# Layer 0's product table goes from SBUF to SBUF, quad by quad, instead of through DRAM

## The chip, the cores and the metric

One core of one Trainium2 chip runs the whole program. The metric is device time in microseconds (us) of one execution; a profile of one execution of the kernel before stands beside three timed runs of it.

## What is computed

Two message passing layers over a graph of 6,250 nodes (160 features each) and 100,000 edges sorted by target node. Layer 0, which the change touches, is this (`_split` cuts 64 scalars and 32 vectors of 3; the edge has 8 and 8):

```python
s1 = einsum('ea,eb,abc->ec', xs, es, W1); s2 = einsum('eai,ebi,abc->ec', xv, ev, W2)
v1 = einsum('ea,ebi,abc->eci', xs, ev, W3); v2 = einsum('eai,eb,abc->eci', xv, es, W4)
tp = concat(s1 + s2, v1 + v2)              # each term scaled; 160 columns
messages = tp @ Wm + bm
agg = segment_sum(messages, row)           # row is src, the gathered node is dst
x = layernorm(2 * x + concat(x, agg) @ Wu + bu)
```

Layer 1 follows with another edge network on the result. Both layers read the same edge list.

## The kernel before

The program has a front phase (`front_phase`), the rest of layer 0 (`layer0`), the edges of layer 1 (`layer1_edges`) and its end (`layer1_nodes`). Each has a fast path for edge lists that fit its tables and a slow one; with these inputs only fast paths run.

**The product table.** For a node and each of the 32 edge channels, the front phase makes the 160 products with the weights, so a node has a row of 32 x 160 numbers (`NB`, `D`). It works by blocks of 128 nodes, 49 of them. TensorE multiplies a block's features by the weights in six units (`unit`, L492 to L496), ScalarE copies each unit from PSUM into one of two tiles `g` of 128 nodes x 32 x 160 (`take_unit`, L591 to L598). Four neighbouring nodes are a *quad*: 4 x 32 = 128 rows of 160 numbers, which is what a matmul over 128 partitions wants. So the table has to turn from "a node in a partition" to "a node and a channel in a partition".

**The way over DRAM.** ScalarE issues one store of the whole `g` tile, 2,560 KB, to `products` in DRAM (L602), and then two loads, of 16 quads each, 1,280 KB, into a ring of five such units in SBUF (`quad_ring`; `load_unit`, L610). When a unit falls on place 0 of the ring, its first three quads are loaded a second time behind the ring's end (L612), so that a window of four quads may cross it.

**The use of the ring.** Edges go in 784 tiles of 128, by pairs of tiles and batches of four; 49 chunks have 16 tiles (8 pairs, 4 batches) each. `expand` (L540, L545) adds up a pair's products with seven matmuls a tile out of the ring; before a chunk's first and fifth pair it waits for the next unit, `u = 2i + 2` and `2i + 3` for chunk i. VectorE builds what these matmuls are multiplied by (`build`, L807, L810), out of edge features that SyncE loads (`load_batch`, L420, L421) and ScalarE spreads to four places (`spread_features`, L620). ScalarE copies each pair's sums to a ring of messages (`copy_pair`, L629, L631), GpSimd scatters them to DRAM (L459).

**The order of the work.** Each engine's program is written out by hand. ScalarE goes pair by pair: `copy_pair` of a pair, then, in the first six pairs of chunk i, one unit of block i + 3. TensorE does the same with `expand`, and `unit` behind it. SyncE goes batch by batch: `load_batch` four to seven batches ahead, which waits until VectorE has built the batch whose place it takes; once a chunk it also loads the node features of a block (`load_x`, L410 to L413), clears a piece of DRAM (L424) and loads some weights (L445). A DMA that an engine issues stands in that engine's one DMA queue.

Of the kernel before, what the change touches and what calls it, by code (L numbers as in the profile page):

```python
# [6 lines left out]
F32 = mybir.dt.float32  # L7
# [6 lines left out]
P = 128  # L14
# [39 lines left out]
NB = 32  # L54
# [92 lines left out]
def build_program(nc, t, out):  # L147
    ctx = ExitStack()
    with ctx:
# [48 lines left out]
        v.src_col = sb("src_col", [P, TILES])  # L198
        v.dst_col = sb("dst_col", [P, TILES])
        v.src_int = sb("src_int", [P, TILES], I32)  # L200
        v.dst_int = sb("dst_int", [P, TILES], I32)
# [21 lines left out]
def front_phase(nc, t, v):  # L223

    with ExitStack() as local:
# [14 lines left out]
        RING = 5  # L240
# [12 lines left out]
        tile_first = v.src_col[:].bitcast(I32)  # L253
# [3 lines left out]
        message = sb("message", [P, TILE_RING, RW])  # L257
        slots_now = [sb(f"slots_now{g}", [P, SET], I32) for g in range(SLOT_SETS)]
# [37 lines left out]
        g_out = [sem(f"g_out{k}") for k in range(2)]  # L296
# [17 lines left out]

        with nc.Block() as block:

            @block.sync
            def _(sp):
                sp.dma_start(v.src_int[:], t["src_cols"]).then_inc(first_loads, 16)
# [43 lines left out]
            def _(dve):  # L363
# [13 lines left out]
                dve.tensor_scalar(bucket_int, v.src_int[:], 7, None, ALU.logical_shift_right).then_inc(apart, 1)  # L377
                dve.tensor_scalar(local_int, v.src_int[:], P - 1, None, ALU.bitwise_and).then_inc(apart, 1)
                for weight, k in ((wa[0:S, :], K1), (wa[S:P, :], K2), (wb[0:S, :], K3), (wb[S:P, :], K4)):
# [9 lines left out]
                      (v.dst_int[:], t["dst_cols"]), (v.a_col[:], t["a_cols"]),  # L389
# [11 lines left out]
        with nc.Block() as block:  # L401

            @block.sync
            def _(sp):
# [66 lines left out]
            def _(pe):  # L471
# [47 lines left out]
                def expand(i, k):  # L519
                    pair = i * (CHUNK // 2) + k  # L520
                    batch, bank_now = pair // 2, p_pair[pair % len(p_pair)]
                    if pair == 0:
                        pe.wait_ge(tables_out, 48)
                        load_words(0)
                        for u in range(2):
                            pe.wait_ge(quads_in[u], 32 if u == 0 else 16)
                    if k % 4 == 0:
                        u = i * 2 + k // 4 + 2
                        if u < UNITS:
                            pe.wait_ge(quads_in[u % RING], (u // RING + 1) * (32 if u % RING == 0 else 16))  # L530
# [49 lines left out]
            def _(act):  # L580
                def take_unit(b, j):
# [4 lines left out]
                    if j == 0 and b >= 2:  # L586
                        act.wait_ge(g_out[b % 2], b // 2 * 16)
# [12 lines left out]
                    if j == PARTS6 - 1:  # L600
                        act.wait_ge(units_taken, n + 1)
                        act.dma_start(v.products[b * P:b * P + P, :], into[:].rearrange("p b d -> p (b d)")).then_inc(g_out[b % 2], 16)  # L602

                def load_unit(u):
                    if u >= UNITS:
                        return
                    b, at = u // 2, u % RING * UNIT
# [15 lines left out]
                def copy_pair(i, k):  # L623
# [10 lines left out]
                    if k % 4 == 3:  # L634
                        load_unit(i * 2 + k // 4 + 4)
# [5 lines left out]
                for b in range(LEAD):  # L641
                    for j in range(PARTS6):
                        take_unit(b, j)
                    if b:
                        load_unit(2 * b - 2)
                        load_unit(2 * b - 1)
# [6 lines left out]
            def _(dve):  # L653
# [72 lines left out]
                def weights():  # L726
                    dve.wait_ge(loaded, 16 * len(late_loads))
                    dve.tensor_copy(v.src_col[:], v.src_int[:])
                    dve.tensor_copy(v.dst_col[:], v.dst_int[:])
# [84 lines left out]
                side = {STARTS_AT: block_bases, STARTS_AT + 1: misfits, len(late_loads) + 3: weights, len(late_loads) + 5: weight_parts}  # L814
# [9 lines left out]
                dve.memset(message[:, :, D:MW], 1.0).then_inc(ones_set, 1)  # L824
# [4 lines left out]
                settle_places(0)  # L829
                tally(1)  # L830
# [37 lines left out]
def layer0(nc, t, v):  # L868
# [6 lines left out]
    with ExitStack() as local:  # L875
# [44 lines left out]
        zeroed, cleared, quads_before = v.quads_in[3], v.quads_in[4], 16 * 19  # L920
# [16 lines left out]
        sums_full = v.sem("n_sums_full", local)  # L937
        h_full = v.sem("n_h_full", local)
# [15 lines left out]
        with nc.Block() as block:  # L954
# [37 lines left out]
            def slow_sync(sp):  # L992
                sp.wait_ge(zeroed, quads_before + 1)
                for r in range(COPIES):
# [16 lines left out]
            def slow_gpsimd(pool):  # L1011
                pool.wait_ge(cleared, quads_before + 16 * 3 * COPIES)
                pool.sem_inc(scatter_done, U)
# [123 lines left out]
            def slow_vector(dve):  # L1137
                dve.memset(flat[:, 0:17 * MW], 0.0).then_inc(zeroed, 1)
                dve.memset(msg[:, :, D:MW], 1.0).then_inc(ones_set, 1)
                dve.wait_ge(ones_set, 2)  # L1140
                dve.sem_inc(messages, 2)
                with dve.Fori(0, TILES // U) as i:
                    for k in range(U):
# [3 lines left out]
                        dve.tensor_copy(source_idx[k][:], v.dst_int[:, bass.ds(tile, 1)]).then_inc(idx_ready, 1)  # L1147
                        dve.wait_ge(edges_in[k], i * 32 + edges_before + 32)
                        chain.link(dve.tensor_scalar(same[:, k, :], targets[:, k, :], v.src_col[:, bass.ds(tile, 1)], None, ALU.is_equal))
                        chain.link(dve.tensor_tensor(scratch[:, k, :], same[:, k, :], v.dump_before[:], ALU.mult))  # L1150
                        chain.link(dve.tensor_reduce(dup[:, k:k + 1], scratch[:, k, :], AX.X, ALU.max))
                        chain.step(dve.tensor_tensor(target_idx[k][:], dup[:, k:k + 1], v.src_col[:, bass.ds(tile, 1)], ALU.max))
# [70 lines left out]
            def slow_tensor(pe):  # L1223
                pe.sem_inc(sums_ready, U)
# [65 lines left out]
            def slow_scalar(act):  # L1290
                with act.Fori(0, TILES // U) as i:
# [12 lines left out]
def layer1_edges(nc, t, v, out):  # L1304
# [6 lines left out]
    with ExitStack() as local:  # L1311
# [51 lines left out]
        end_dve = v.sem("end_dve", local)  # L1363
        edges_in = [v.sem(f"e_edges_in{k}", local) for k in range(U)]
# [6 lines left out]
        placed = v.sem("e_placed", local)  # L1371
        short_in = v.sem("e_short_in", local)
# [51 lines left out]
        with nc.Block() as block:  # L1424
# [40 lines left out]
            def slow_sync(sp):  # L1465
                sp.wait_ge(zeroed, 1)
# [150 lines left out]
            def slow_vector(dve):  # L1617
                dve.memset(msg[:], 0.0).then_inc(zeroed, 1)
                dve.wait_ge(cleared, CLEARS)
                dve.sem_inc(parts_dve, 2)  # L1620

                def prepare(i, k):
# [5 lines left out]
                    chain.link(dve.tensor_scalar(same[:, k, :], targets[:, k, :], v.dst_col[:, bass.ds(tile, 1)], None, ALU.is_equal))  # L1628
                    dve.tensor_copy(source_idx[k][:], v.src_int[:, bass.ds(tile, 1)]).then_inc(idx_ready, 1)
                    chain.link(dve.tensor_tensor_reduce(out=scratch[:, k, :], in0=same[:, k, :], in1=v.dump_before[:], scale=1.0, scalar=0.0,  # L1630
                                                        op0=ALU.mult, op1=ALU.max, accum_out=dup[:, k:k + 1]))
                    chain.step(dve.tensor_tensor(target_idx[k][:], dup[:, k:k + 1], v.dst_col[:, bass.ds(tile, 1)], ALU.max))
# [386 lines left out]
```

## Time and profile before

| | us |
|---|---|
| three runs | 2669.48, 2676.08, 2672.76; median 2672.76 |
| the profiled execution: its time / span of its trace | 2677.71 / 2675.9 |
| front phase, expanding: first to last matmul of L540 and L545 | 67.5 to 1243.7 |
| one chunk of 16 tiles in it, (1243.7 - 67.5) / 49 | 24.0 |
| the rest of layer 0, then layer 1 | to 1650, to 2675.9 (about, by the profile's slices) |

The span is cut in the profile into slices and groups of instructions: a group's busy time is the sum of its instructions, its idle time is what the engine stood still just before them, with what ended that. "DMA share" is the mean busy share of the core's 16 DMA engines; "PEclk" the granted TensorE clock as a share of 2.4 GHz. A queue's row tells packets, megabytes and the share of the 16 engines' time that the packets took.

### The profile page before, as it was taken

To read this page: it belongs to the slowest core of one execution; us is meant where nothing else is said; L and a number is where in the kernel's file an instruction comes from. 1 tells how busy PE (TensorE), PEld (TensorE's weight loads), DVE (VectorE), ACT (ScalarE), POOL (GpSimd) and SP (SyncE) were. 2 spreads that over 40 slices of the span, in tenths; PEclk is the share of its full clock that TensorE was granted. 3 is DMA by queue.
4 is the path that set the end of the run, shared out by engine and by line. 5 is a ranking of instruction groups with operands and counts; after the bars stand their busy time and mean duration, and the time that the engine had idled before them with its cause. 6 is when DMAs were issued, how large, how long until landed. Compare 5 with 4: busy or idle time off the path is not lost. (4 is left out here: it accounts for less than half of the span.)

```text
span 2675.9 us, 51473 instructions
## 1 busy us (share of the span) xinstructions
PE 2431.0 (91%) x15408; PEld 2138.7 (80%) x15408; DVE 1886.3 (70%) x5414; ACT 1110.8 (42%) x2570; POOL 1562.3 (58%) x1670
## 2 busy tenths in 40 slices
PE   4999999999999999996999997999999989999997
PEld 1777777777777777775899996888888889888886
DVE  6767776777667767773677775777777777777775
ACT  2665666666666666652122221222222222222222
POOL 0566666666666666666000002777777777777774
PEclk8999999999999999998999997999999999999998
DMA  6799999999988888883788785433333333333332
GB/s 231 257 333 298 311 326 322 316 313 322 298 290 289 290 297 289 287 293 107 272 292 278 268 273 165 107 86 86 86 102 84 87 91 96 85 87 98 88 87 64
DMA packets 416998, 558.64 MB, mean 209 GB/s; under 512 B 73393, under 2 KB 354848, under 8 KB 404133
## 3 DMA queue, kind: packets, MB, share of 16 engines
q10 hardware_dynamic: 217680, 262.22, 29.5%
q0 software_dynamic: 78640, 139.64, 18.3%
q1 hardware_dynamic: 120406, 153.35, 17.9%
q8 instruction: 146, 2.39, 0.4%
q14 instruction: 126, 1.03, 0.1%
HBM read 326.92 MB, written 228.11 MB: 207 GB/s over the span
## 5 line engine op out<-in xcount | busy, mean ns | idle before, releaser
L459 POOL DMA_INDIRECT placed<-message,slots_now x784 | 762.6, 973 | 466.0 <-ACT message L631 280.0
L1494 POOL DMA_INDIRECT f_y<-y_table,b_rec x782 | 759.5, 971 | 252.7 <-issue 179.5
L540 PEld LDWEIGHTS g_bank<-quad_ring,front_work 128*128 128x128 f32 x4704 | 660.5, 191 | 163.7 <-issue 161.2
L540 PE MATMUL g_bank<-quad_ring,front_work 128*128 x4704 | 734.3, 306 | 55.9 <-issue 50.5
L807 DVE SCALAR_TENSOR_TENSOR front_work<-g_bank,quarter_node,front_work 128x512 f32<-128x512 f32 x588 | 404.5, 743 | 135.6 <-issue 56.5
L1688 PE MATMUL e_bank<-f_msg,f_hot 128*126 128x160 f32 x1564 | 350.5, 306 | 34.3 <-DVE f_msg L1573 33.2
L620 ACT COPY front_work<-front_work 32x512 f32<-32x512 f32 x588 | 362.4, 616 | 19.5 <-issue 8.6
L1693 PE MATMUL e_bank<-f_msg,f_hot 128*126 128x160 f32 x1564 | 323.1, 309 | 38.7 <-DVE f_msg L1573 38.2
L1677 PE MATMUL e_bank<-fc,b_hidden 100*128 100x192 f32 x1564 | 322.3, 328 | 0.0
L1570 DVE TENSOR_TENSOR f_msg<-e_bank,f_y 128x256 f32<-128x256 f32 x391 | 164.8, 422 | 219.8 <-issue 192.0
L1774 ACT COPY block_sums<-e_bank 126x320 f32<-126x320 f32 x196 | 83.6, 426 | 554.8 <-PE e_bank L1688 540.5
L1688 PEld LDWEIGHTS e_bank<-f_msg,f_hot 128*126 128x126 f32 x1564 | 256.1, 190 | 56.7 <-issue 55.2
L1693 PEld LDWEIGHTS e_bank<-f_msg,f_hot 128*126 128x126 f32 x1564 | 244.2, 190 | 70.0 <-DVE f_msg L1573 67.9
L631 ACT COPY message<-g_bank 128x320 f32<-128x320 f32 x392 | 167.0, 426 | 300.1 <-PE g_bank L545 300.0
L1171 PE MATMUL z_bank<-big,work 128*128 128x161 f32 x1764 | 255.7, 303 | 30.2 <-DVE work L1086 29.8
L1677 PEld LDWEIGHTS e_bank<-fc,b_hidden 100*128 100x128 f32 x1564 | 269.2, 192 | 5.7
L1171 PEld LDWEIGHTS z_bank<-big,work 128*128 128x128 f32 x1764 | 246.7, 192 | 30.5 <-DVE work L1086 29.9
L1549 DVE SCALAR_TENSOR_TENSOR f_hot<-count_row,b_column,b_rec 128x168 f32<-128x168 f32 x782 | 270.2, 386 | 0.3 <-issue 0.2
L1573 DVE TENSOR_TENSOR f_msg<-e_bank,f_y 128x192 f32<-128x192 f32 x782 | 238.7, 346 | 0.0
L492 PE MATMUL g_bank<-w_first,x_alone 128*128 128x512 f32 x392 | 207.6, 616 | 19.3 <-DMA x_alone<-in_x_t 16.9
L1052 POOL DMA_DIRECT2D length_parts<-work x48 | 25.6, 540 | 338.1 <-ACT work L1266 338.0
L1768 ACT ACTIVATE b_hidden<-e_bank 100x512 f32<-100x512 f32 x196 | 116.9, 596 | 131.4 <-PE e_bank L1668 128.2
(251 smaller groups left out, 3096.6 us busy)
## 6 DMA issues: line engine op xcount, KB each, us to landing
products<-g ACTq DMA_DIRECT2D x49, 2560.0 KB, 9.5
quad_ring<-products ACTq DMA_DIRECT2D x98, 1280.0 KB
big<-placed SPq DMA_DIRECT2D x49, 1458.0 KB, 7.1
b_lengths<-length_parts SPq DMA_DIRECT2D x294, 60.0 KB
placed<-zeros SPq DMA_DIRECT2D x24, 648.0 KB, 5.4
front_work<-in_e_t SPq DMA_DIRECT2D x196, 64.0 KB
placed<-message,slots_now POOLq DMA_INDIRECT x784, 3.4
f_y<-y_table,b_rec POOLq DMA_INDIRECT x782
```

The source lines that it names most:

```text
L459: pool.indirect_dma_start(v.placed[:, :], bass.IndirectOffsetOnAxis(slots_now[tile // SET % SLOT_SETS][:, tile % SET:tile % SET + 1], 0), ...
L492: last = pe.matmul(into[:], xs[j][:], wa[:], start=True, stop=True)
L540: pe.matmul(bank_now[:, n * D:n * D + D], spread[batch % SPREADS][:, j, q * P:q * P + P], ring[:, bass.ds(slot + j, 1), :].rearrange("p a ...
L620: last = act.copy(features[h][32 * n:32 * n + 32, :, :], features[h][0:32, :, :])
L807: dve.scalar_tensor_tensor(spread[batch % SPREADS][:, j, :], p_node[h % 2][:], v.quarter_node[:, j:j + 1], flat, ALU.is_equal, ALU.mult)
L1171: last = pe.matmul(p_agg[k % 2], hot[k % 2][:, j, :], placed_rows[k][:, j, 0:MW], start=(j == 0), stop=(j == ROWS - 1))
L1494: pool.indirect_dma_start(f_y[:, at, :], None, v.y_table[:, :], bass.IndirectOffsetOnAxis(b_rec[d % LOAD_RING][:, b % LOADED, 2 * c + n, 0 ...
L1549: dve.scalar_tensor_tensor(f_hot[:, r, :, :], v.count_row[:, 0:SUB].unsqueeze(1).broadcast_to([P, 4, SUB]), b_column[b % COLUMNS][:, j:j + 1],
L1573: last = dve.tensor_tensor(f_msg[:, r + n, :, S:D].rearrange("p g (i c) -> p g i c", i=3), w[:, n, 128:192].rearrange("p (g c) -> p g c", ...
L1677: last = pe.matmul(p_rad[pair % 3][:, 192 * n:192 * n + 192], b_hidden[b % HIDDEN_RING][:, 2 * c + n, :], v.fc2[:], start=True, stop=True)
L1688: return pe.matmul(p_acc[b % 2][0:3 * SUB, D:MSG], f_hot[:, r, 1:4, :].rearrange("p s n -> p (s n)"), f_msg[:, r, 1, :], start=(c == 0 and ...
L1693: return pe.matmul(p_acc[b % 2][0:3 * SUB, 0:D], f_hot[:, r, 0:3, :].rearrange("p s n -> p (s n)"), f_msg[:, r, 0, :], start=False, stop=F ...
```

## The change

The store to DRAM and the loads from it are gone from ScalarE, with their semaphores `g_out`. SyncE has instead a function `load_quads(u)`: 16 DMAs a unit, each from four partitions of a `g` tile (a quad: 4 x 32 x 160 numbers, 80 KB) straight into 128 partitions of the ring, and three more when the unit falls on place 0. The ring has six units instead of five. A unit waits until its block's `g` tile is full and until the chunk half that last used the unit's place has been expanded. ScalarE may overwrite a `g` tile when the two units out of it have landed. What TensorE and ScalarE compute of the products is as before.

```diff
-        RING = 5
+        RING = 6
...
+        def landed(u):
+
+            return 16 * (u // RING + 1) * (UNIT + (WRAP if u % RING == 0 else 0))
...
+                def load_quads(u):
+                    if u >= UNITS:
+                        return
+                    b, at, into = u // 2, u % RING * UNIT, quads_in[u % RING]
+                    sp.wait_ge(units_taken, b * PARTS6 + PARTS6)
+                    if u >= RING:
+                        sp.wait_ge(expanded, (u - RING + 2) * (CHUNK // 4))
+                    of_quad = lambda n: g[b % 2][4 * (u % 2 * UNIT + n):4 * (u % 2 * UNIT + n) + 4, :, :]
+                    for n in range(UNIT):
+                        sp.dma_start(ring[:, at + n, :], of_quad(n)).then_inc(into, 16)
+                    for n in range(WRAP if u % RING == 0 else 0):
+                        sp.dma_start(ring[:, RING_QUADS + n, :], of_quad(n)).then_inc(into, 16)
+
-                for b in range(2):
+                for b in range(3):
                     load_x(b)
-                load_x(2)
+                for u in range(4):
+                    load_quads(u)
                 sp.wait_ge(tables_out, 32)
                 for batch in range(4):
                     load_batch(batch)
+                load_quads(4)
                 load_x(3)
                 for c in range(CHUNKS):
                     for h in range(4):
...
                         if h == 2 and c + 4 < FAST_BLOCKS:
                             load_x(c + 4)
+                        if h % 2:
+                            load_quads(2 * c + 5 + h // 2)
...
-                            pe.wait_ge(quads_in[u], 32 if u == 0 else 16)
+                            pe.wait_ge(quads_in[u], landed(u))
...
                     if j == 0 and b >= 2:
-                        act.wait_ge(g_out[b % 2], b // 2 * 16)
+                        for u in range(2 * b - 4, 2 * b - 2):
+                            act.wait_ge(quads_in[u % RING], landed(u))
...
-                    if j == PARTS6 - 1:
-                        act.wait_ge(units_taken, n + 1)
-                        act.dma_start(v.products[b * P:b * P + P, :], into[:].rearrange("p b d -> p (b d)")).then_inc(g_out[b % 2], 16)
-
-                def load_unit(u):
...
-                    act.wait_ge(g_out[b % 2], b // 2 * 16 + 16)
-                    quads = v.products.rearrange("(g n) (b c) -> (n b) g c", n=4, b=NB)
-                    act.dma_start(ring[:, at:at + UNIT, :], quads[:, u * UNIT:u * UNIT + UNIT, :]).then_inc(quads_in[u % RING], 16)
-                    if u % RING == 0:
-                        act.dma_start(ring[:, RING_QUADS:, :], quads[:, u * UNIT:u * UNIT + WRAP, :]).then_inc(quads_in[0], 16)
```

To make room, four index tiles (`src_int`, `dst_int`, `src_col`, `dst_col`) are no longer kept in SBUF: the front phase reads the sources out of a work tile, `block_bases` moves ahead of VectorE's loop because its input now lies in the message tile, and two casts fall out of `weights`. The slow paths, which needed the table in DRAM and the index tiles, load and make them themselves; they do not run with these inputs.

The order of the instructions shows two places. The first is SyncE's queue at the start, behind the loads of the first three blocks' features; `g0` and `g1` are the two tiles of products, `id_rows` and `in_e32_t` belong to `load_batch`. Before:

```order
L410 DMA x_alone00<-in_x_t 64x128
L411 DMA x_alone01<-in_x_t 32x128
L412 DMA x_alone02<-in_x_t 32x128
L413 DMA x_alone03<-in_x_t 32x128
L420 DMA id_rows0<-near_rows 1x512
L421 DMA front_work<-in_e32_t 32x512
```

Now:

```order
L413 DMA x_alone03<-in_x_t 32x128
L436 DMA quad_ring<-g0 128x1x160 x16
L438 DMA quad_ring<-g0 128x1x160 x3
L436 DMA quad_ring<-g0 128x1x160 x16
L436 DMA quad_ring<-g1 128x1x160 x32
L420 DMA id_rows0<-near_rows 1x512
L421 DMA front_work<-in_e32_t 32x512
```

The 67 quads of the first four units stand ahead of the first batch of edges. The second place is SyncE's queue in a chunk in the middle of the loop, as it is now; before, the rows of L436 and L438 were not there:

```order
L420 DMA id_rows1<-near_rows 1x512
L421 DMA front_work<-in_e32_t 32x512
L436 DMA quad_ring<-g0 128x1x160 x16
L420 DMA id_rows2<-near_rows 1x512
L421 DMA front_work<-in_e32_t 32x512
L410 DMA x_alone00<-in_x_t 64x128
L411 DMA x_alone01<-in_x_t 32x128
L412 DMA x_alone02<-in_x_t 32x128
L413 DMA x_alone03<-in_x_t 32x128
L420 DMA id_rows3<-near_rows 1x512
L421 DMA front_work<-in_e32_t 32x512
L436 DMA quad_ring<-g1 128x1x160 x16
```

A chunk's queue had 8 DMAs of batches and 4 of node features; 32 to 35 quads have come among them, 16 ahead of the third batch and 16 ahead of the next chunk's first.

## Rows read from the trace of the kernel before

**Rows 1.** The page: busy time by engine, and three of the lines in 40 slices.

```profile
PE 2431.0 (91%) x15408; PEld 2138.7 (80%) x15408; DVE 1886.3 (70%) x5414; ACT 1110.8 (42%) x2570; POOL 1562.3 (58%) x1670
...
PE   4999999999999999996999997999999989999997
...
PEclk8999999999999999998999997999999999999998
DMA  6799999999988888883788785433333333333332
```

**Rows 2.** Windows: length, then busy time of PE, PEld, DVE, ACT, POOL, clock, DMA share, GB/s.

```profile
60.00:1244.00 1184.00, 1121.24 (x6602) 913.64 (x6602) 830.42 (x1862) 736.86 (x1636) 752.38 (x774) 0.99 0.90 296
```

**Rows 3.** Waits from 200 to 1200 us: total us, times, longest.

```profile
PE g_bank L540 <- DMA quad_ring<-products: 3.3, 3, 2.6
```

**Rows 4.** The front's DMA queues from 200 to 1200 us: packets, MB, share of 16 engines; issues.

```profile
q10 hardware_dynamic: 182250, 219.33, 66.1%
q0 software_dynamic: 31518, 54.48, 16.8%
q1 hardware_dynamic: 24259, 27.99, 8.3%
...
quad_ring<-products ACTq DMA_DIRECT2D x83, 1280.0 KB
products<-g ACTq DMA_DIRECT2D x41, 2560.0 KB, 9.5
```

**Rows 5.** SyncE's timeline, issues: start us, us to issue; 128 partitions of 640 bytes each.

```profile
1311.00 0.43 SPq L980 DMA_DIRECT2D own_table<-own  x1
```

**Rows 6.** ScalarE's timeline at an issue behind a large DMA of its own queue.

```profile
582.02 0.37 ACTq L610 DMA_DIRECT2D quad_ring<-products  x1
582.42 8.13 ACTq L612 DMA_DIRECT2D quad_ring<-products  x1
```

**Rows 7.** SyncE's timeline at the last store, 76 rows of 640 bytes.

```profile
2672.59 0.27 SPq L1864 DMA_DIRECT2D out<-grouped  x1
```

**Rows 8.** DMA view of 0.14 us of that store, 2673.85 to 2673.99.

```profile
DMA packets 20, 0.01 MB, mean 91 GB/s; under 512 B 0, under 2 KB 20, under 8 KB 20
```

**Rows 9.** DMA view of its last stretch, 2674.40 to 2674.90.

```profile
DMA packets 18, 0.01 MB, mean 23 GB/s; under 512 B 0, under 2 KB 18, under 8 KB 18
```

**Rows 10.** ScalarE's timeline at the start: last copies of block 0, and its store.

```profile
25.06 0.41 ACT L597 COPY g<-g_bank 128x256 f32<-128x256 f32 x1
25.32 0.43 ACT L598 COPY g<-g_bank 128x256 f32<-128x256 f32 x1
25.78 0.37 ACTq L602 DMA_DIRECT2D products<-g  x1
```

**Rows 11.** SyncE's timeline at the start: the last load of block 2, the first batch.

```profile
26.46 1.38 SPq L413 DMA_DIRECT2D x_alone<-in_x_t  x1
27.94 1.02 SPq L420 DMA_DIRECT2D id_rows<-near_rows  x1
```

**Rows 12.** TensorE's timeline: the first and the last pair that is expanded.

```profile
67.45 3.56 PE L540 MATMUL g_bank<-quad_ring,front_work 128*128 x12 [0.45 <-issue]
...
1243.26 0.43 PE L545 MATMUL g_bank<-quad_ring,front_work 128*128 x2
```

**Rows 13.** DMA issues of the page: a copy of 128 rows of 640 bytes, us to landing.

```profile
y_table<-y SPq DMA_DIRECT2D x49, 80.0 KB, 2.0
```

More of the change, by code:

```diff
@@ L812, in build @@
                     last.then_inc(built, 1)
-                side = {STARTS_AT: block_bases, STARTS_AT + 1: misfits, len(late_loads) + 3: weights, len(late_loads) + 5: weight_parts}
+                side = { STARTS_AT + 1: misfits, len(late_loads) + 3: weights, len(late_loads) + 5: weight_parts}
                 def between(i, h):
@@ L829, in _ @@
                 settle_places(0)
+                block_bases()
+                dve.memset(message[:, :, D:MW], 1.0).then_inc(ones_set, 1)
                 tally(1)
@@ L919, in layer0 @@
         rows_in, scattered, placed_before = v.scattered[U:2 * U], v.scattered[0:U], 16 * CHUNKS
-        zeroed, cleared, quads_before = v.quads_in[3], v.quads_in[4], 16 * 19
+        zeroed, cleared, quads_before = v.quads_in[3], v.quads_in[4], 16 * 16 * 16
+        made = rows[1]
+        x_first, x_rest = work[:, 20 * P:21 * P], work[:, 21 * P:22 * P]
+        wa, wb, wc = work[:, 24 * P:28 * P], work[:, 28 * P:30 * P], work[0:S, 30 * P:36 * P]
+        src_int, dst_int = v.sb("n_src_int", [P, TILES], I32, local), v.sb("n_dst_int", [P, TILES], I32, local)
+        src_col = v.sb("n_src_col", [P, TILES], F32, local)
+        weights_in, weights_ready = v.sem("n_weights_in", local), v.sem("n_weights_ready", local)
+        x_in, table_out = v.sem("n_x_in", local), v.sem("n_table_out", local)
         idx_ready, idx_before = v.ids_spread, BATCHES
@@ L992, in slow_sync @@
             def slow_sync(sp):
+                sp.dma_start(src_int[:], t["src_cols"]).then_inc(weights_in, 16)
+                sp.dma_start(dst_int[:], t["dst_cols"]).then_inc(weights_in, 16)
                 sp.wait_ge(zeroed, quads_before + 1)
+                sp.dma_start(wa[0:S, :], t["w1"]).then_inc(weights_in, 16)
+                sp.dma_start(wb[0:S, :], t["w3"]).then_inc(weights_in, 16)
+                for m in range(2):
+                    sp.dma_start(wa[S + V * m:S + V * m + V, :], t["w2"]).then_inc(weights_in, 16)
+                    sp.dma_start(wb[S + V * m:S + V * m + V, :], t["w4"]).then_inc(weights_in, 16)
+                sp.dma_start(wc[0:V, 0:512], t["w2"]).then_inc(weights_in, 16)
+                sp.dma_start(wc[0:V, 512:768], t["w4"]).then_inc(weights_in, 16)
+                with sp.Fori(0, FAST_BLOCKS) as i:
+                    at = bass.ds(i * P, P)
+                    sp.dma_start(x_first[0:96, :], t["x_t"][0:96, at]).then_inc(x_in, 16)
+                    sp.dma_start(x_rest, t["x_rest_t"][:, at]).then_inc(x_in, 16)
+                    sp.wait_ge(table_taken, i + 1)
+                    sp.sem_inc(passed, 1)
+                    sp.dma_start(v.products[at, :], made.rearrange("p b d -> p (b d)")).then_inc(table_out, 16)
+                    sp.wait_ge(table_out, i * 16 + 16)
+                    sp.sem_inc(passed, 1)
                 for r in range(COPIES):
@@ L1290, in slow_scalar @@
             def slow_scalar(act):
+                with act.Fori(0, FAST_BLOCKS) as i:
+                    act.wait_ge(table_full, i + 1)
+                    for j in range(4):
+                        act.copy(made[:, 8 * j:8 * j + 8, 0:S], bank[j][:].rearrange("p (b c) -> p b c", c=S))
+                    four, five = [bank[k][:].rearrange("p (h b c) -> p h b c", h=2, c=V) for k in (4, 5)]
+                    for c in range(3):
+                        act.copy(made[:, 8 + 8 * c:16 + 8 * c, S + V * c:S + V * c + V], four[:, 0, :, :])
+                    act.copy(made[:, 0:8, S + 2 * V:D], four[:, 1, :, :])
+                    for c in range(2):
+                        last = act.copy(made[:, 0:8, S + V * c:S + V * c + V], five[:, c, :, :])
+                    last.then_inc(table_taken, 1)
                 with act.Fori(0, TILES // U) as i:
```

72 lines of the change are left out of this document (44 added, 28 removed).

## The prediction

> **What bounds the kernel now.** I read the page first. Its slices [rows 1] show TensorE at nine tenths or more nearly everywhere after the first slice, at full clock, and the DMA engines nearly as busy, but only in the front phase, the first 19 slices. That is the phase that the change touches, so the next view is the windows of it: from 60 to 1244 us TensorE is busy 1121 of 1184 us [rows 2]. It stands still for 63 us, 1.3 us a chunk of 24.0 us (49 chunks from 67.5 to 1243.7 us [rows 12]). Third, the waits: of these 63 us TensorE waited for the ring only 3.3 us in the thousand from 200 to 1200 [rows 3]. Fourth, the DMA view of the same thousand: the DMA engines are 91% busy with three queues (66.1 + 16.8 + 8.3%), 66.1% with the table's store and loads, which move 2,560 KB and twice 1,280 KB a block at large sizes [rows 4]. So the table's trip to DRAM is the largest transfer of the phase, and almost wholly hidden behind TensorE. A change of it can give back little: at most the 63 us. It can cost much, if the new trip takes longer than a chunk.
>
> **The change, part by part.** *Removed from ScalarE:* 49 stores and 118 loads. Their issues are short (0.37 us) except the second load of a unit on place 0, which was held up to 8.13 us behind the unit ahead of it [rows 6]. ScalarE has a third of its time free (737 of 1184 us busy [rows 2]), so these stalls were covered, and removing them is worth only what TensorE lost by them, inside the 63 us. I take 0 for it; the ends are 0 and -63 us. *Small edits:* block_bases moves some 3 us ahead of the loop, two casts fall out of weights; both lie beside TensorE's wait for the table or its work. I cost them at nothing; without the cover they are 3 us at the start.
>
> *Added to SyncE:* 98 units of 16 quads and 17 x 3 second copies, 1,619 DMAs. Issuing one of 128 rows of 640 bytes takes SyncE 0.43 us [rows 5]. 33 a chunk make 14 us of the 24.0, beside its 14 DMAs a chunk of now, 6 us at the same price: SyncE could just do it, as long as no issue is held up.
>
> *How long a quad takes.* This is the term that decides, and the trace has no copy like it: it reads four partitions, 20 KB each, and writes 128. The nearest row is the program's last store, 76 rows of 640 bytes, 48 KB [rows 7]. While it is alone, 20 packets of 640 bytes start in 0.14 us, 91 GB/s [rows 8]. Near its end it is 18 packets in 0.50 us, 23 GB/s [rows 9], or 28 ns a packet: one engine alone. 91 is four times 23, so this copy had four of the 16 engines, while the front's large copies keep them 91% busy. 76 rows divide into four lots of 19 and into no larger number of equal lots up to 16. A quad has four rows on its source side. So I take it that four engines carry each quad. The Trainium skill, DMA: Bandwidth & Descriptors, section Why a DMA increments its semaphore by 16 and not by 1, says that a DMA runs on the largest number of engines up to 16 that divides the slowest dimension of both its sides; by it 4 and 128 give four engines, and the sum below stands, where sixteen would give the first rival; the 76 rows on four agree.
>
> Two prices follow. Four engines at the pace of rows 8: 81,920 bytes / 91 GB/s = 0.90 us a quad. One row's worth at a time, at the pace of rows 9: 81,920 / 23 = 3.56 us. What lies between is how far four engines get in each other's way when they read neighbouring rows of the same quad, all quads in one queue in the same order. The store does not settle it: its engines did not finish together, which is why it ends at 23 GB/s. I take the geometric middle, 1.79 us, because both ends of the nearest row's own rate, 91 and 23, were seen in one copy; it is a choice, and both ends stay in the range.
>
> *What of it lies beside other work.* A block has 33 quads on average: 59 us at 1.79. A chunk of TensorE's work is 24.0. So the cover is gone and **the DMA of the quads becomes the bound of the front phase**; even at 0.90 us it is 29.8 us, and the same four engines also carry their part of the other queues (16.8 + 8.3% [rows 4], 6.0 us a chunk). At 1.79 I let those packets pass in the time that the four engines wait for each other.
>
> *The new waits, and what is queued behind them.* In SyncE's queue the third batch of a chunk's edges stands behind the 16 quads of unit 2c + 5, and the first of the next chunk behind those of 2c + 6. When a queue is full, the issuing engine is held (8.13 us in rows 6), so these batches arrive when the quads are nearly done. ScalarE waits for them in `spread_features`, and behind that wait stand the last two copies of a unit (0.41 and 0.43 us [rows 10]), without which SyncE may not begin the next block. So the DMA engines run dry once a chunk for about 0.8 us of copies plus 2.0 us from issue to landing [rows 13]: 3 us, 49 times, 147 us. TensorE, waiting in long pieces, may be granted less clock; with 59 us for 24 of work that is covered.
>
> *Start and end.* Block 0 is in `g` at 25.75 us [rows 10] and SyncE is free at 27.9 [rows 11]; then the quads flow. After the last unit two chunks are left to do, 48 us.
>
> *Sum.* 28 + 1,619 x 1.79 (2,898) + 147 + 48 = 3,121 us for the end of the expanding, against 1,243.7 [rows 12]: +1,877. On the profiled execution's 2,677.7 that is 4,555. It stood 5 us above the median of the three runs, so I say **4,550 us**. With 0.90 us a quad, the others' 6.0 us x 49 and the gaps it is 28 + 1,457 + 294 + 147 + 48 = 1,974, +730, so 3,410; with neither of these 290 more than now, 2,965. With 3.56 it is 28 + 5,764 + 147 + 48 = 5,987, +4,743, so 7,420.
>
> **Rivals.**
> *Sixteen engines carry a quad (not slower).* If the sharing goes by the 128 rows of the destination, a block's 2.7 MB takes 2.7 / 0.296 = 9 us at the front's rate [rows 2], the DMA load falls by about a third of its bytes and TensorE stays the bound. Gain: up to 63 us less. Cost: the first batch of edges stands behind 67 issues x 0.48 us, so it is issued at 60 us instead of 27.9, and the first pair some 5 us later than 67.5; and a wait of ScalarE for the batch behind 16 issues (8 us) in each half chunk, mostly in its free third. 2,650 to 2,700; say 2,670. For it: the copy's destination looks like every fast copy of the trace. Against it: the 76 rows. The point from which it decides: a chunk's quads in under 24.0 us, 0.73 us each. Chance 0.13, faster and same about evenly.
> *Four engines, not in each other's way.* 3,410 us, down to 3,100 if the gaps and the other packets hide. For it: rows 8 ran so. Against it: there the four read rows far apart. Chance 0.27.
> *One row at a time.* All four engines work on the same quad, whose rows lie side by side, and get one engine's rate in all: 7,420 us. For it: order of queue is the same in all four. Against it: an engine that is ahead goes on to the next quad, and so they fall apart. Chance 0.21. The Trainium skill, SBUF — State Buffer, section Door 1: The DMA port swizzle, gives one port to partitions 0 to 3, with 27.6 GB/s measured for 1 MiB; by it a quad alone would take 3.0 us, an estimate, and the whole 28 + 4,806 + 147 + 48, so 6,460. No run here shows such a copy yet.
> *SyncE's issue as the bound.* If an issue is 1.02 us, as some are at the start [rows 11], 33 of them and the rest make some 39 us a chunk: the same time as the second rival, and counted there.
>
> **How the numbers follow.** The forecast, a shared source between the two prices, has 0.39; its own range is 3,700 to 5,500. A measurement of this kernel tells 0.3% (8 us) from no change. Slower is 0.39 + 0.27 + 0.21 = 0.87, same 0.06, faster 0.07. The range should leave out 0.2: the 0.13 of the first rival and the outer ends of the second and third; 3,100 to 7,000.
>
> **What would show it.** Right: TensorE's largest wait in the front is for `quad_ring` (or ScalarE's for its DMA); the front phase is 50 to 70 us a chunk; the DMA share falls to about a quarter, as four engines of 16 work; issues on SyncE are held for microseconds; layer 1 is as before. The step on four engines is wrong if the DMA share in the front stays far above a quarter while the quads move, and the forecast with it if a chunk still takes 24 us. The size is read from a unit: 16 quads in 14 us mean the second rival, in 29 the forecast, in 57 the third.

## The result and the profile after

The changed kernel takes 5,003 us (8 runs, 4,990 to 5,011) against 2,672 us (8 runs) for the kernel before: 1.872 times, 95% interval 1.870 to 1.874. The profiled execution's span is 5,013.1 us. All of the loss is in the front phase: expanding ends at 3,584.4 us instead of 1,243.7, and what follows takes 1,429 us, where it took 1,432.

The page of the kernel after, the lines that answer to [rows 1] and [rows 4]:

```profile
PE 2666.9 (53%) x15408; PEld 2316.1 (46%) x15408; DVE 1906.7 (38%) x5412; ACT 1089.2 (22%) x2570; POOL 1561.3 (31%) x1670
...
PE   2343343434343433434343334343599899999998
...
PEclk6667676767666666767676666666799899999999
DMA  2222222222222222222222222222378633333332
...
q1 hardware_dynamic: 333970, 285.61, 22.3%
```

For the first 28 slices nothing is busy: TensorE stands at two to four tenths, every other engine at three or less, and the DMA engines, at eight and nine tenths before, at two. Where all shares fall together, either a chain of waits sets the pace or something that the mean over 16 DMA engines hides. The window from 200 to 3,500 us of the same kernel (columns as in [rows 2]) says it in one row: TensorE busy 1,291 of 3,300 us, DMA share 0.27.

```profile
200.00:3500.00 3300.00, 1291.27 (x6233) 1030.99 (x6232) 808.67 (x1766) 675.52 (x1550) 710.14 (x732) 0.68 0.27 66
```

What is waited for, in the waits of the same stretch (total us, times, longest):

```profile
POOL placed L476 <- ACT message L636: 2408.0, 183, 33.5
ACT front_work L625 <- DMA front_work<-in_e_t: 2368.8, 96, 35.1
...
PE g_bank L509 <- ACT g L609: 1237.4, 45, 32.1
...
PE g_bank L534 <- DMA front_work<-in_e_t: 755.8, 46, 18.0
```

None of the large waits is for a quad. GpSimd waits for messages that ScalarE copies, ScalarE waits 2,369 of 3,300 us, twice a chunk, for a batch of edge features, and TensorE for ScalarE or for the same batch. Why a load of 64 KB is so late stands in SyncE's timeline, here one chunk of the kernel after:

```profile
2007.73 29.18 SPq L436 DMA_DIRECT2D quad_ring<-g  x16
2036.95 0.46 SPq L420 DMA_DIRECT2D id_rows<-near_rows  x1
2037.45 1.13 SPq L421 DMA_DIRECT2D front_work<-in_e_t  x1
...
2042.17 0.32 SPq L421 DMA_DIRECT2D front_work<-in_e_t  x1
2044.07 30.03 SPq L436 DMA_DIRECT2D quad_ring<-g  x16
2074.14 1.69 SPq L462 DMA_DIRECT2D w_post<-in_w_out  x1
...
2078.24 12.61 SPq L436 DMA_DIRECT2D quad_ring<-g  x7
```

Sixteen issues take 29.18 us, 1.82 each, where a free issue took 0.43 [rows 5] and none of a quad here under 0.53. The batch is issued behind them. An issue row tells how long SyncE is held, and not how long the copy takes: the last of the sixteen is issued at 2036.91, and from 2037 to 2039 the same queue (q1 of the DMA view: packets, MB, share of 16 engines) still moves at the pace of the quads.

```profile
q1 hardware_dynamic: 152, 0.09, 22.2%
```

The unit's 2,048 packets of 640 bytes run from 2009.0 to 2041.0, which is 2.00 us a quad, and the next unit's first starts at 2045.3. From the first quad to the last, 27 to 3,548 us, packets of quads are under way for 3,239 of 3,521 us: their copies bound the front phase. ScalarE's timeline at the same place closes the ring:

```profile
2041.50 1.87 ACT L625 COPY front_work<-front_work 32x512 f32<-32x512 f32 x3 [21.16 <-DMA front_work<-in_e_t]
2043.40 0.37 ACT L615 COPY g<-g_bank 128x256 f32<-128x256 f32 x1
2043.67 0.38 ACT L616 COPY g<-g_bank 128x256 f32<-128x256 f32 x1
```

The batch ends 21 us of waiting; behind the spreading stand the last two copies of a block, and 0.02 us after these SyncE issues the next unit (2044.07). The waits at the top of the view are here the last links of the chain, and their cause, the quads ahead in the queue, stands on another engine.

### The profile page after: what moved, and what is told of

The parts are those of the page before. It is cut to its first block and busy times, and to the rows that moved or that the text cites. A ratio compares the mean times of both kernels' runs of the same rounds, so it can differ in the third digit from the quotient of the medians.

```text
span 5013.1 us, 53014 instructions
## 1 busy us (share of the span) xinstructions
PE 2666.9 (53%) x15408; PEld 2316.1 (46%) x15408; DVE 1906.7 (38%) x5412; ACT 1089.2 (22%) x2570; POOL 1561.3 (31%) x1670
## 5 line engine op out<-in xcount | busy, mean ns | idle before, releaser
L509 PE MATMUL g_bank<-w_first,x_alone 128*128 128x512 f32 x392 | 272.6, 789 | 1324.0 <-ACT g L609 1284.8
L557 PE MATMUL g_bank<-quad_ring,front_work 128*128 x4704 | 870.3, 344 | 0.5 <-issue 0.5
L557 PEld LDWEIGHTS g_bank<-quad_ring,front_work 128*128 128x128 f32 x4704 | 798.1, 223 | 121.2 <-issue 118.8
L795 DVE COPY slots_now<-slot 128x8 int32<-128x8 int32 x98 | 22.6, 230 | 1937.3 <-ACT message L636 1937.3
L509 PEld LDWEIGHTS g_bank<-w_first,x_alone 128*128 128x128 f32 x392 | 83.6, 250 | 1344.0 <-ACT g L609 1300.1
L534 PE MATMUL g_bank<-id_rows,ones 1*128 1x512 bf16 x196 | 96.2, 492 | 864.2 <-DMA front_work<-in_e_t 859.4
L534 PEld LDWEIGHTS g_bank<-id_rows,ones 1*128 1x128 bf16 x196 | 18.6, 95 | 996.4 <-DMA front_work<-in_e_t 871.0
```

Source lines behind the costliest of these rows:

```text
L509: last = pe.matmul(into[:], xs[j][:], wa[:], start=True, stop=True)
L557: pe.matmul(bank_now[:, n * D:n * D + D], spread[batch % SPREADS][:, j, q * P:q * P + P], ring[:, bass.ds(slot + j, 1), :].rearrange("p a ...
```

## The experiments

Three questions: is it the number of DMA engines or the place that they read, what does SyncE's order add, and is anything in the change worth keeping? For each run "us a quad" is the mean of its issue rows on SyncE, the time for which SyncE is held, and a chunk is the time from first to last expanding matmul through 49. "By packets" is the time in which packets of quads are under way, through 1,619; the packets run on behind the last issue of a unit, for 4.1 us on average in the kernel after.

**1. The same quads from DRAM.** The store and its semaphores are back, and 128 rows of the table are read instead of four partitions; ring, order and number of copies are the change's.

```diff
+                    quads = v.products.rearrange("(g n) (b c) -> (n b) g c", n=4, b=NB)
+                    of_quad = lambda n: quads[:, u * UNIT + n, :]
```

> The same 1,619 copies of 80 KB on SyncE, in the same order and into the same ring of six, but their source is DRAM again: ScalarE stores the block there, and a quad is read as 128 rows of 640 bytes. Theory (four source rows mean four engines, which is what makes a quad take 1.79 us): sixteen engines carry a quad, issues on SyncE fall from 1.79 to about 0.45 us, TensorE bounds the chunk again at 24 to 26 us, time 2,650 to 2,800. Rival (many small copies on SyncE's queue are slow as such, or hold up the batches behind them): issues stay above 1 us, a chunk above 35 us, time above 3,200.

3,143 us, ratio 1.178 (1.174 to 1.182), 33.3 us a chunk. SyncE's timeline:

```profile
1500.74 7.50 SPq L438 DMA_DIRECT2D quad_ring<-products  x16
...
1511.66 0.31 SPq L422 DMA_DIRECT2D front_work<-in_e_t  x1
1523.86 8.21 SPq L438 DMA_DIRECT2D quad_ring<-products  x16
```

Sixteen issues in 7.5 us, 0.47 each: the source alone made them slow. So the theory is right on the issue and wrong on the time, and neither outcome came whole: SyncE stands for 12 us ahead of the next unit, which waits for the store, with batches queued behind. Over the whole run it waits 275 us for the store and 272 for a place in the ring to come free. The other source is worth 1,860 of the 2,331 us; the other 470 are something else.

**2. Four rows that don't lie side by side.** Still four source partitions, so by the divisor step still four engines, but four apart, or 32 apart. The places then hold other nodes' rows.

```diff
-                    of_quad = lambda n: g[b % 2][4 * (u % 2 * UNIT + n):4 * (u % 2 * UNIT + n) + 4, :, :]
+                    def of_quad(n):
+                        first = 4 * u % 8 * UNIT + 16 * (n // 4) + n % 4
+                        return g[b % 2][first:first + 13:4, :, :]
```

> As the change, but a quad is read from four partitions that are four apart (p, p+4, p+8, p+12) instead of neighbours; the quads then hold other nodes than the reference's, so the sums of layer 0 are of other rows. Theory (the four engines of a quad hold each other up because its rows are neighbours): a quad takes 0.9 to 1.1 us, 16 of them 14.5 to 18, and the time falls by 1,619 x 0.7 to 0.9 us, to 3,550 to 3,900. Rival (a packet of 640 bytes from SBUF to SBUF takes its 44 to 49 ns on an engine whatever its neighbours): a quad stays at 1.79 us, time 4,950 to 5,050.

```diff
+                    of_quad = lambda n: g[b % 2][u % 2 * UNIT + n:u % 2 * UNIT + n + 97:32, :, :]
```

> As the change, but a quad is read from partitions p, p+32, p+64, p+96; other nodes than the reference's. If only neighbouring rows disturb each other: as with rows four apart, 0.9 to 1.1 us a quad, 3,550 to 3,900. If the four engines are disturbed whatever rows they read: 1.79 us, 5,000. The Trainium skill, SBUF - State Buffer, section Door 1: The DMA port swizzle, puts p and p+32 on one port and p+64 and p+96 on one other; by it two engines share a port and a quad lies between, an estimate of 1.2 to 1.5 us, 4,000 to 4,550.

3,403 us with 0.84 us a quad, and 4,465 us with 1.47, against 5,003 with 1.79; by packets it is 1.03, 1.66 and 2.00. Bytes, order, issues and destination are the same, so **where the four rows lie is a cause by itself**. These are single runs, 1,600 and 538 us from the changed kernel, whose eight lie within 21. The first lies below what its theory gave, the second inside the outcome that lay between.

**3. A quad as four copies of one node.** A copy's two sides (32 pieces in one partition, 32 partitions) now divide into sixteen.

```diff
+                        for m in range(4):
+                            node = 4 * (u % 2 * UNIT + n) + m
+                            sp.dma_start(ring[NB * m:NB * m + NB, into_place, :], g[b % 2][node:node + 1, :, :]).then_inc(into, 16)
```

> The changed kernel with each quad cut into four copies, one node each: one partition read (20 KB), 32 partitions written, four times the DMAs (6,476) from SyncE in the same places of its queue. Such a copy's both sides divide into sixteen, where the quad's source divides into four. If sixteen engines carry it and may read one partition's place as fast as they like, SyncE's issue bounds: four times 0.43 to 0.47 us, 1.7 to 1.9 us a quad, 62 to 72 us a chunk, 4,600 to 5,100 us, with more than eight packets under way while a copy runs. If the one place that all read sets the pace whoever reads (the port of the Trainium skill, SBUF - State Buffer, section Door 1: The DMA port swizzle: 27.6 GB/s, so an estimate of 3.0 us a quad), 100 to 110 us a chunk and 6,400 to 6,900 us. If one engine carries a copy whose source is one partition: 0.9 us a node at 23 GB/s, 3.6 us a quad, about 7,400 us.

6,056 us; four issues of 0.608 us, 2.43 us a quad, 90 us a chunk: between two of the three outcomes. The pace is SyncE's own here, as its timeline shows:

```profile
2081.48 41.55 SPq L437 DMA_DIRECT2D quad_ring<-g  x64
```

Of the 6,476 issues 82% take 0.590 to 0.592 us, while those held by a full queue scatter (0.53 to 3.44 in the kernel after), and the last packet of a unit ends 1.8 us behind the last issue instead of 4.1. With 0.04 us between two issues that is 0.63 us for the 20,480 bytes of a node, or 32 GB/s. The DMA view of these kernels in stretches in which next to nothing but quads moves (queue q1: packets, MB, share of 16 engines). After, 2030 to 2036:

```profile
q1 hardware_dynamic: 429, 0.27, 21.5%
```

Rows four apart, 1505 to 1510:

```profile
q1 hardware_dynamic: 717, 0.45, 28.3%
```

Rows 32 apart, 1533 to 1540:

```profile
q1 hardware_dynamic: 636, 0.39, 22.6%
```

Node by node, 2058 to 2066:

```profile
q1 hardware_dynamic: 608, 0.26, 39.1%
```

The rates are 0.27 / 6 us = 45 GB/s (41 over a whole unit, at 2.00 us a quad), 0.45 / 5 = 90, 0.39 / 7 = 56 and 0.26 / 8 = 32. The first three stay near a quarter of 16 engines; 90 is the 91 of [rows 8], four engines that are in nobody's way. The last has more engines at work (39%) and the lowest rate of all, but that rate is the pace of SyncE's issues: whether sixteen engines on one partition could move more is not shown. What the run shows is that its packets are slow: a packet of a quad takes 114 ns on average, against 49 in the kernel after, 43 with rows 32 apart and 32 with rows four apart. So both steps are needed: four engines cap a quad at 81,920 bytes / 90 GB/s = 0.91 us, and the neighbouring rows halve the rate, to 45. The Trainium skill, SBUF — State Buffer, section Door 1: The DMA port swizzle, sorts partitions to ports so that rows four apart (within 32) have a port each, p and p + 32 share one and p + 64 has another, with 27.6 GB/s measured for one port. By it four apart is four ports (110 GB/s, an estimate), 32 apart two (55, an estimate), one node one (27.6): the 56 of the run agrees with it, and 90, less than four ports, is the rate of four engines in [rows 8] too. The kernel after, 45, and one node at a time, 32, lie above one port. That an engine ahead is already at the next quad, at another port, would explain both; it fits, and was not shown by itself.

**4. The same quads, issued by GpSimd.** The copies are the same, in another queue: they stand among GpSimd's scatters, and the batches of edges no longer stand behind them.

```diff
-                        if h % 2:
-                            load_quads(2 * c + 5 + h // 2)
...
+                def next_quads(i, k):
+                    if k % 8 == 7:
+                        load_quads(2 * i + 5 + k // 8)
```

> The changed kernel with the same quads, SBUF to SBUF, issued by GpSimd in place of SyncE, among its scatters. Theory (four rows of a quad are read through one place whatever queue brings them, but GpSimd's queue may deal the packets to other engines than the four): if the source's partitions decide, 1.5 to 1.8 us a quad and 4,300 to 5,000 us; if the four engines decide and GpSimd's queue takes sixteen, under 1.0 us a quad, then GpSimd's own issue, about 1 us a copy as for its scatters, bounds at 33 and more us a chunk: 3,100 to 3,500 us. Rival (neither, four engines again and GpSimd's issue on top): over 5,000.

3,547 us, 41.7 us a chunk: the second outcome, a little over its range. GpSimd's timeline, then its window from 1000 to 1800:

```profile
1518.10 10.82 POOL L470 DMA_DIRECT2D quad_ring<-g  x16
1529.22 1.04 POOL L458 DMA_INDIRECT placed<-message,slots_now  x1 [0.30 <-issue]
```

```profile
1000.00:1800.00 800.00, 518.29 (x2514) 413.66 (x2513) 330.08 (x733) 279.99 (x627) 709.15 (x914) 0.82 0.65 107
```

GpSimd is busy 709 of 800 us: 33 issues of 0.68 us, and twice eight scatters in 10.0 us (from 1529.22 to the next unit at 1539.21), make 42 us a chunk, so it is the bound, and the DMA share is 0.65 instead of 0.27. From this queue the same rows of the same partitions move in 1.26 us a quad (41.7 / 33) or less, against 2.00 by packets from SyncE's. The Trainium skill, DMA: Bandwidth & Descriptors, section Why a DMA increments its semaphore by 16 and not by 1, says that a DMA from ScalarE or SyncE takes the lowest-numbered engines, and one from GpSimd that has fewer than sixteen takes consecutive ones from a cursor that moves on. The trace agrees in the share (0.65); whether a quad had four changing engines or sixteen it doesn't tell. So what SyncE's queue does with its quads, and not the source alone, is a part of the loss.

**5. SyncE's order.** First the batches go to ScalarE's queue, then, in the next run, each unit stands two batches later in SyncE's queue instead.

```diff
-                            load_batch(batch)
...
+                    act.dma_start(id_rows[h][:], v.near_rows[:, edges]).then_inc(edges_in[h], 16)
+                    act.dma_start(features[h][0:32, :, :].rearrange("p a b -> p (a b)"), t["e32_t"][:, edges]).then_inc(edges_in[h], 16)
```

> As the change, but from the fifth batch on ScalarE issues the loads of a batch's edges (identifiers and features) on its own DMA queue, one batch ahead of where it spreads them; SyncE's queue keeps the quads and the node features. Theory (the 11 us a chunk in which SyncE issues no quad come from batches that stand behind 16 quads, and from ScalarE's copies behind them): these gaps fall to some 3 us a chunk, quads stay at 1.79 us, a chunk falls from 70 to 60 to 64 us, time 4,500 to 4,700. Rival (the gaps are waits for the ring or the tile g): gaps stay at 10 us a chunk, time 4,950 to 5,050.

```diff
-                load_quads(4)
...
-                            load_quads(2 * c + 5 + h // 2)
+                            load_quads(2 * c + 4 + h // 2)
```

> The changed kernel with one thing moved: each unit of quads stands two batches later in SyncE's queue, so that a batch of edges is issued ahead of the quads instead of behind them. What is copied, and how, is the same. Theory (four engines on one port's partitions set 1.79 us a quad, the order of the queue only adds the gaps, 11 us a chunk): 1.79 us stays, ScalarE's wait for the batch shrinks from 2,480 us to under 1,000, gaps of 3 to 6 us a chunk, a chunk of 62 to 66 us, 4,550 to 4,800 us in all. Rival (the gaps are the DMA engines' own, from block to block): 5,000 as before. Rival (the order is the main cost): under 4,000.

4,721 us (a little above what was expected) and 4,959 us (the theory missed; it is within 1% of the 5,000 of the first rival, for which the order is not the cause). In the second the waits of the whole run show where the stall went:

```profile
ACT front_work L624 <- DMA front_work<-in_e_t: 1220.8, 54, 50.0
...
ACT g L608 <- DMA quad_ring<-g: 1085.8, 36, 57.6
```

Half of ScalarE's wait for the batch (2,480 us over the whole run of the kernel after) is gone, and nearly as much, 1,029 us more than the 57 of the kernel after, has come as its wait for the quads themselves, which must have left a tile `g` before it is written again. In the first run TensorE waits instead for node features behind the quads, 431 us in the thousand from 1000 on. With a queue this slow, whoever is behind it waits; reordering renames the wait, and buys 44 us of 2,331 (or 282, with the batches in another queue). The packets say why there is so little to buy: in the kernel after only 282 us of the front phase pass between two units with no packet of a quad under way, in these two runs 103 and 224, while a quad stays at 1.94 and 2.01 by packets.

With four rows apart the same move of the units:

> The kernel of e2_rows_four_apart (a quad's copy reads four rows that lie four apart, so other nodes' rows land in a place) with each unit two batches later in SyncE's queue, as in f1. It stood at 3,403 us with 38.4 us a chunk, of which 27.6 are issues of quads and 10.0 gaps. Theory (with four engines the quads' own time bounds, and what SyncE issues between them adds): as in f1 a little less, 36 to 38 us a chunk, 3,300 to 3,400. Rival (the gaps were ScalarE's wait for the batch and hide here): 28 to 31 us a chunk, 2,900 to 3,050.

3,279 us, 35.8 us a chunk instead of 38.4, just under the theory: 27.9 us of quads and 7.3 in stretches of over 1 us between them.

**6. Is a way over DRAM with SyncE's issue any good?** The quads of experiment 1 two batches later:

> The kernel of e1_dram_source (the table stored to DRAM as before the change and loaded quad by quad by SyncE into a ring of six) with each unit of quads two batches later in SyncE's queue. It stood at 3,143 us. Theory (the rest of its loss is that batches of edges stand behind quads that wait for the store): ScalarE's wait for the batch goes from 210 us in the thousand to under 50, a chunk takes 24 to 26 us, 2,660 to 2,760 us. Rival (33 small copies a chunk, or their 14 to 16 us of issue on SyncE, cost it): 3,000 to 3,150 as before. No gain over the kernel before is expected of it: at most 63 us of TensorE's standing still are to be had.

2,860 us, ratio 1.071 (1.070 to 1.073): neither. SyncE's timeline:

```profile
905.19 12.87 SPq L438 DMA_DIRECT2D quad_ring<-products  x16
...
920.29 7.51 SPq L438 DMA_DIRECT2D quad_ring<-products  x16
...
931.36 14.07 SPq L438 DMA_DIRECT2D quad_ring<-products  x16
```

The mean issue is 0.61 us; 33 make 20.3 us, and 6.3 us between the units for SyncE's other DMAs make 26.6 of the chunk's 27.6. Here **SyncE's issue is the bound**, and ScalarE's store has a part in it, though it stands in another queue: the 345 quads that are issued in the 9 us after a store's issue take 1.14 us each, the other 1,274 take 0.47. So the units go whole, 2 DMAs a chunk:

```diff
+                    sp.dma_start(ring[:, at:at + UNIT, :], quads[:, u * UNIT:u * UNIT + UNIT, :]).then_inc(into, 16)
+                    if u % RING == 0:
+                        sp.dma_start(ring[:, RING_QUADS:, :], quads[:, u * UNIT:u * UNIT + WRAP, :]).then_inc(into, 16)
```

> The way over DRAM as before the change, with one load of 16 quads a unit, but the loads are issued by SyncE, behind the batches, into the ring of six; the store stays on ScalarE. Theory (TensorE bounds the front phase, the table's trip is hidden, a ring of six and the freed ScalarE queue are worth at most a part of the 63 us in which TensorE stood still): 2,640 to 2,680 us, same as before or up to 1 per cent faster. Rival (the load behind SyncE's order stalls batches as in e1_dram_source): 2,750 to 2,950.

2,650 us against 2,669 of the kernel before in the same call: ratio 0.993 (0.992 to 0.994), 0.7% less and inside its theory: the one version here that is **below the kernel before**, by little. The window that answers to [rows 2]:

```profile
60.00:1230.00 1170.00, 1121.59 (x6626) 913.13 (x6626) 828.11 (x1859) 740.50 (x1636) 762.19 (x779) 0.99 0.89 298
```

TensorE stands still for 48 us instead of 63: some of the 63 us were to be had, as the prediction bounded them, but by another way. Which part of it gave them? With a ring of five:

```diff
-        RING = 6
+        RING = 5
```

> The kernel of f3 (table over DRAM, one load of 16 quads a unit, issued by SyncE behind the batches) with the ring of five units as before the change. f3 took 0.7 per cent less than the kernel before. Theory (the gain is from the sixth unit, which lets a load start half a chunk earlier): 2,660 to 2,690 us, same as before. Rival (the gain is from ScalarE's queue freed of issues that were held up to 8 us): 2,640 to 2,655 us as f3.

And with six, but the loads on ScalarE, half a chunk earlier:

```diff
+                    if k % 4 == 3:
+                        load_unit(i * 2 + k // 4 + 5)
```

> The kernel of f3 (table over DRAM in whole units, ring of six) with the loads issued by ScalarE as before the change, each half a chunk earlier than there, which the sixth unit allows. f3 with SyncE's issue took 2,650 us, 0.7 per cent less than the kernel before; with a ring of five it took 2,915. Theory (ScalarE's issues, held up to 8 us, were all but covered; the gain of f3 is from the sixth unit and the earlier load): 2,645 to 2,660 us. Rival (the gain is from taking the held issues off ScalarE): 2,664 to 2,680, same as before.

2,915 us (ratio 1.090, 1.087 to 1.092) and 2,687 us (1.006, 1.004 to 1.008): each is outside both of its expectations. In the first SyncE waits in a load for a place to come free, 697 us over the run, with batches behind it (SyncE's timeline, 12.4 us without an issue):

```profile
715.75 0.31 SPq L422 DMA_DIRECT2D front_work<-in_e_t  x1
728.48 0.39 SPq L436 DMA_DIRECT2D quad_ring<-products  x1
```

In the second ScalarE comes to the load so early that its own store has not landed (waits, 200 to 1200 us):

```profile
ACT message L629 <- DMA products<-g: 140.6, 28, 6.5
```

So SyncE's issue needs the sixth unit (265 us). Whether a sixth unit alone, with ScalarE loading when it did before, gives a part of the 19 us was not tried.

## Why the prediction was right, and where it missed

The forecast was 4,550 us, the time is 5,003; it lies in the range and in the forecast's own. Its likeliest case was the one that happened; two terms of its sum were too small.

- **What bounds the kernel.** Right: TensorE did the front phase with the trip hidden, so a change of the trip could give little. Experiment 6 took 15 of the 63 us.
- **Four engines, from 76 = 4 x 19.** Right: share 0.27, as a quarter, and 90 GB/s in experiment 2, the price of rows 8. The second rival's 3,410 us is experiment 2's 3,403, with less for the quads (1,661 us by packets, for 1,751 with the others' packets) and more for the gaps (256, for 147).
- **1.79 us a quad, a choice between 0.90 and 3.56.** The sum's term is time of the DMA engines, and by packets that is 2.00 us a quad, 3,239 us in all for 2,898: **this term is the largest part of the error**, 341 of 463 us. SyncE's 1,619 issues sum to 2,904.5 us, 1.794 each, but that hit is luck: part of each unit is moved behind its last issue. The mechanism, neighbours in each other's way, is shown by experiment 2; nothing in the trace before told where between the ends it lay.
- **The gaps: 147 us forecast, 282 measured.** They are 94 and 3.0 us long on average: the forecast length, but twice a chunk and not once. The chain of the first was as foretold, batch behind quads, then two copies, then the next block. From 2040.98, the last packet of a unit, it is 0.5 us to the end of ScalarE's wait, **1.87 of spreading that stands ahead of the copies** and that I had not priced, 0.6 of copies, and 1.2 from the issue to the first packet at 2045.30. The second, without a wait for ScalarE, is where SyncE issues DMAs of its own (2074.14 to 2078.24); its packets leave 1.4 us free there. By SyncE's issues the gaps are 614 us, as they hold the packets behind each last issue.
- **Start and end.** 27 us for 28 and 36 for 48; so 27 + 3,239 + 282 + 36 = 3,584.
- **SyncE could just do it.** Not settled for sixteen engines. The 80 KB copies from DRAM took 0.61 us in experiment 6 and 0.47 where no store was close, but a quad's issue in the kernel after was never under 0.53: 33 of these and the 6 us of SyncE's other DMAs are 23.5 of the 24.0 us of a chunk. No run has the first rival's 2,670 us. Copies of 80 KB on sixteen engines, with the trip over DRAM that the rival did not have, took 3,143 us in the change's order and 2,860 in a better one.
- **The signs.** A chunk of 69.9 us, at the edge of 50 to 70; 16 quads in 29.18 us of issue, for 29, though 32.0 by packets; layer 1 as before. The wait showed as ScalarE's for the batch and not as anyone's for `quad_ring`, though the quads were the cause.

The Trainium skill's 3.0 us for a lone quad (SBUF — State Buffer, section Door 1: The DMA port swizzle) gave 6,460 us; by the measurements it is 2.00 us and 5,003 for the change, whose quads are not alone in the queue. Experiment 3's 6,056 us is no test of it, as SyncE's issue sets the pace there.

## What to carry to other kernels

Before a copy replaces a trip over DRAM, count how many equal lots both of its sides divide into, how far apart in SBUF the rows lie that it reads, and how often it must be issued: 80 KB from four rows moved at 90 GB/s with the rows four apart and at 45 with the rows side by side. A trip that is hidden costs little (here at most 63 us), and its replacement is paid from the first microsecond by which it exceeds the stage's bound. Time a copy by its packets too: the row of its issue tells only how long the issuing engine was held. When an engine's queue is slow, price everything that is behind it up to the next issue, the engine's own other issues too; moving things in the queue may only rename the wait.

## What the runs showed of the hardware

The same packets of 640 bytes took 32 ns on average when a copy read rows four apart, 49 when it read four neighbours and 114 when it read one partition. An issue on SyncE has no one price: 0.47 us for 80 KB copies from DRAM and 0.88 behind a store in another queue (7.50 and 14.07 us for 16), 0.59 for most copies of one node, never under 0.52 for a quad and 1.8 on average when its queue is behind.

And TensorE's clock followed its stalls: granted 0.68 over the front phase, 0.99 before. In its timeline of the kernel after, the first twelve matmuls behind a wait of 16 us take twice the time of the same twelve 5.6 us later. These are its two levels of 1.2 and 2.4 GHz: granted 0.50 from 2042.0 to 2045.7, 0.99 from 2047.6 to 2049.5. It cost little here, as TensorE does not stand in the chain that holds the quads:

```profile
2041.53 0.60 PE L534 MATMUL g_bank<-id_rows,ones 1*128 1x512 bf16 x1 [16.01 <-DMA front_work<-in_e_t]
2042.06 3.57 PE L557 MATMUL g_bank<-quad_ring,front_work 128*128 x12
...
2047.65 1.79 PE L557 MATMUL g_bank<-quad_ring,front_work 128*128 x12
```
